# An attention stage laid out transposed, with its matmuls in array tiles and four new instruction orders

## The chip, the cores and the metric

One core of a Trainium2 chip runs the whole program. Its engines are TensorE (PE; its weight loads are listed as PEld), VectorE (DVE), ScalarE (ACT), GpSimd (POOL) and SyncE (SP, which here only issues DMAs). The metric is the device time of one execution in microseconds, as the median of several runs.

## The reference

Sixteen sequences of 128 tokens, width 512, all fp32, pass through two layers: a state-space layer with a feed-forward block whose weights come from a table, then attention over compressed latents with a mixture of experts behind it. The change lies in the attention:

```
x = layernorm(h)
cq = rmsnorm(x @ Wcq) * g_q                 # 192 wide
ckv = rmsnorm(x @ Wckv) * g_kv              # 128 wide
q = [cq @ Wdq, rope(cq @ Wdqr)]             # 16 heads of 32 + 64
k = [ckv @ Wdk, rope(x @ Wkr)]              # the 64 rotated are shared by the heads
o = softmax(q @ k.T / sqrt(96)) @ (ckv @ Wdv)
h = h + o @ Wo
```

Behind it each token is normalized again, a router of 64 experts picks four, and its row is scattered to slots in DRAM, from which the last stage reads.

## The kernel before, in words

Each engine runs an instruction list of its own, and semaphores tie the lists together. Stages are divided by barriers. Attention goes over eight pairs of sequences (j = 0 to 7; p = 0, 1 in a pair); pairs 1 to 6 are a hardware loop on each engine. Two rings of four PSUM banks each serve the results that ScalarE takes (banks 0 to 3) and those that VectorE takes (4 to 7). Routing of pair j - 1 and the latents of pair j + 1 run inside pair j; the scatters of pair j - 2 too, on POOL, and POOL waits at L707 until they have landed before it lets go of xr.

In a pair TensorE makes, for each sequence with its 128 tokens on the partitions of the output, three query products of 512 columns (a matmul over 128 rows of the latent, L1104, and one over its other 64, L1105), keys (L1108) and values (L1110). VectorE rotates the rope part (L1890 to L1894) and copies the keys (L1897). TensorE transposes queries and keys head by head (L1120, recorded as L766, as all transposes are), 64 in a pair, and ScalarE copies them to qT and kT with a head's 96 values on the partitions. `HEAD_STEPS` (L379) sets the order from there: S, scores of four heads (L1144) into one bank, for which VectorE takes the maximum (L1909, L1910) and ScalarE the exponential with the row sum (L1467); T, transposes of the four (L1151); V, the product with the values (L1159) into a tile with tokens on the partitions; and X, C, L, the next pair's transposed x, latents (L1078) and transposed latents. Then VectorE divides by the row sums (L1929), the result is transposed (L1169) and projected with Wo (L1175). Routing turns the normalized rows (`route_turn`, L1180), VectorE copies them (L1962), logits follow (L1193), and places (L1201).

## Time and profile before

| what | value |
|---|---|
| median of three runs | 1739.6 us (1737.7 to 1741.88) |
| the profiled execution | 1726.4 us, its span 1724.6 us |
| TensorE busy | 1577.4 us (91%) |
| TensorE weight loads busy | 1111.6 us (64%) |
| VectorE busy | 826.6 us (48%) |
| ScalarE busy | 637.5 us (37%) |
| POOL busy | 418.1 us (24%) |
| mean granted TensorE clock | 0.919 |

Busy shares are means over stages that differ. Matmuls are pipelined, so busy time of TensorE holds overlap. An fp32 matmul leaves two records of MATMUL, a transpose one. The profiled execution is 13.2 us shorter than the median of the timed ones.

### The profile page before, as it was taken

To read this page: it belongs to the slowest core of one execution; us is meant where nothing else is said; L and a number is where in the kernel's file an instruction comes from. 1 tells how busy PE (TensorE), PEld (TensorE's weight loads), DVE (VectorE), ACT (ScalarE), POOL (GpSimd) and SP (SyncE) were. 2 spreads that over 40 slices of the span, in tenths; PEclk is the share of its full clock that TensorE was granted. 3 is DMA by queue.
4 is the path that set the end of the run, shared out by engine and by line. 5 is a ranking of instruction groups with operands and counts; after the bars stand their busy time and mean duration, and the time that the engine had idled before them with its cause. 6 is when DMAs were issued, how large, how long until landed. Compare 5 with 4: busy or idle time off the path is not lost.

```text
span 1724.6 us, 27002 instructions
## 1 busy us (share of the span) xinstructions
PE 1577.4 (91%) x8944; PEld 1111.6 (64%) x8944; DVE 826.6 (48%) x1671; ACT 637.5 (37%) x1496; POOL 418.1 (24%) x500
## 2 busy tenths in 40 slices
PE   5989999699999999799999999999965999999998
PEld 3545555487878878556856757658654866666677
DVE  5578897453313121335555555655544433232255
ACT  5666776233111111143643534535412322222121
POOL 3456775100000000001041431422435012112110
PEclk8688998699999999879998899998976999999999
DMA  4434444000000000310010100000001258888964
GB/s 168 165 100 134 144 145 61 6 1 1 0 1 1 1 1 1 109 79 1 2 50 1 48 31 10 24 11 7 10 6 63 76 151 250 265 245 257 271 195 138
DMA packets 68020, 139.07 MB, mean 81 GB/s; under 512 B 19136, under 2 KB 19648, under 8 KB 67136
## 3 DMA queue, kind: packets, MB, share of 16 engines
q1 hardware_dynamic: 53568, 112.51, 20.1%
q0 software_dynamic: 14336, 25.13, 6.1%
q8 instruction: 59, 0.97, 0.2%
q14 instruction: 57, 0.47, 0.1%
HBM read 99.09 MB, written 47.02 MB: 85 GB/s over the span
## 4 chain that ended last, share of the span: by engine, by line
PE 62%; issue 7%; POOL 4%; DVE 4%; ACT 2%; DMA 1%; POOLq 1%; DVEq 0%; SPq 0%; ACTq 0%
PE psum L927 37%; PE psum L766 6%; PE psum L1159 3%; PE psum L1175 3%; PE psum L971 3%; PE psum L1144 2%; PE psum L986 2%; POOL slots_x L704 2%; POOL slots_meta L704 1%; PE psum L1105 1%; PE psum L1104 1%; PE psum L1193 1%; PE psum L1078 1%; DMA rb<-in_rb 1%; DMA slots_meta<-meta,islot 1%
## 5 line engine op out<-in xcount | busy, mean ns | idle before, releaser
L1782 DVE TENSOR_TENSOR sg<-sg,psum 128x512 f32<-128x512 f32 (+1 forms) x76 | 52.3, 688 | 353.8 <-PE psum L927 353.6
L1378 ACT ACTIVATE sg<-psum 128x512 f32<-128x512 f32 (+1 forms) x76 | 45.5, 599 | 278.1 <-PE psum L927 278.1
L1261 ACT ACTIVATE qt<-mb,lutb,lutd 128x832 f32<-128x832 uint8 x140 | 142.3, 1070 | 5.0 <-DVE wreg L1574 3.6
L927 PE MATMUL psum<-xhi,whi 128*128 128x512 f32 (+1 forms) x352 | 140.3, 399 | 1.8 <-DVE xlo L1751 1.5
L927 PE MATMUL psum<-xhi,wlo 128*128 128x512 f32 (+1 forms) x352 | 139.6, 397 | 0.0
L927 PE MATMUL psum<-xlo,whi 128*128 128x512 f32 (+1 forms) x352 | 139.3, 396 | 0.0
L1242 ACT ACTIVATE hhi<-sg 128x512 fp32r<-128x512 f32 (+1 forms) x76 | 48.0, 632 | 197.1 <-DVE sg L1782 197.1
L1467 ACT ACTIVATE pb<-psum,nmx 128x128 f32<-128x128 f32 x256 | 90.1, 390 | 66.6 <-DVE nmx L1910 66.6
L927 PE MATMUL psum<-xhiS,shi 128*128 128x512 f32 x256 | 104.7, 409 | 1.6 <-DVE xlo L1751 1.5
L927 PE MATMUL psum<-xlo,shi 128*128 128x512 f32 x256 | 101.1, 395 | 0.0
L927 PE MATMUL psum<-xhiS,slo 128*128 128x512 f32 x256 | 100.9, 394 | 0.0
L661 POOL TENSOR_SCALAR veps<-mv 128x1 f32<-128x1 f32 x32 | 9.4, 293 | 366.8 <-DVE mv L1711 325.0
L694 POOL TENSOR_SCALAR veps<-mv 128x1 f32<-128x1 f32 x32 | 6.1, 191 | 375.5 <-DVE mv L1843 314.3
L853 PEld LDWEIGHTS psum<-xg,lg 64*64 64x64 f32 x2048 | 73.9, 151 | 32.8 <-issue 21.0
L835 PE MATMUL psum<-segr,cst 128*128 128x512 f32 x128 | 78.1, 697 | 17.2 <-ACT lg L1274 15.6
L1574 DVE COPY_PREDICATED qt<-psum,qt 128x832 f32<-128x832 uint8 x80 | 85.9, 1088 | 6.9 <-ACT qt L1261 2.6
L679 POOL DMA_INDIRECT acc<-yE,xix x32 | 50.2, 1569 | 142.5 <-DMA acc<-yE,xix 136.6
L853 PE MATMUL psum<-xg,lg 64*64 64x16 f32 x2048 | 83.0, 218 | 0.2
L873 PE MATMUL psum<-owT,yT 128*128 128x512 f32 x128 | 80.0, 782 | 1.6 <-ACT yT L1242 1.6
L927 PEld LDWEIGHTS psum<-xhi,whi 128*128 128x128 f32 (+1 forms) x352 | 65.8, 187 | 19.4 <-DVE xlo L1751 3.5
L927 PEld LDWEIGHTS psum<-xhi,wlo 128*128 128x128 f32 (+1 forms) x352 | 65.8, 187 | 16.8
L927 PEld LDWEIGHTS psum<-xlo,whi 128*128 128x128 f32 (+1 forms) x352 | 66.0, 187 | 16.4
(253 smaller groups left out, 3511.1 us busy)
## 6 DMA issues: line engine op xcount, KB each, us to landing
wE<-in_wexp SPq DMA_DIRECT2D x32, 1024.0 KB, 7.6
wE<-in_wexp SPq DMA_DIRECT2D x32, 512.0 KB, 5.2
acc<-zrow SPq DMA_DIRECT2D x33, 256.0 KB, 5.1
qi<-in_lutidx SPq DMA_DIRECT2D x20, 416.0 KB, 3.7
slots_x<-zrow SPq DMA_DIRECT2D x32, 256.0 KB, 4.5
xgE<-slots_x SPq DMA_DIRECT2D x32, 256.0 KB, 4.8
wE<-acc SPq DMA_DIRECT2D x32, 256.0 KB, 3.9
wreg<-in_shw SPq DMA_DIRECT2D x1, 4096.0 KB, 12.4
```

What stands on the lines that cost most here:

```text
L704: e.indirect_dma_start(dst, bass.IndirectOffsetOnAxis(ap=islot[:, p, k:k + 1], axis=0), src, None, bounds_check=E * CAP - 1, oob_is_err=Fa ...
L766: return e.transpose(dst, src, ident[0:w, 0:w])
L835: e.matmul(a_bank(("S", i, g)), cst[:, C_GT:C_GT + P], segr[:, g, :, :].rearrange("p a b -> p (a b)"), start=True, stop=True).then_inc(act ...
L853: t = e.matmul(psum[z, 4 + i % 2, c:c + HP], lg[z, g, h, :], xg[z, i % 2, c:c + HP], start=True, stop=True)
L873: t = e.matmul(ps, yT[:, k, :], owT[:, k, :], start=k == 0, stop=k == KD - 1)
L927: t = e.matmul(out, lhs[x], rhs[y], start=first and n == 0, stop=last and n == 2)
L971: t = e.matmul(ps[r], xgT[:, h, k, r], wE[:, h, x, 0:2 * D].rearrange("p (c k n) -> p k c n", c=2, k=KD)[:, k], start=k == 0, stop=k == KD ...
L1159: t = e.matmul(ob_ps[p][:, c:c + HD], pT[:, p, g % 2, h * P:(h + 1) * P], va[:, p, c:c + HD], start=True, stop=True)
L1261: e.activation(qt[:, t - 1, :] if t else wreg[:, chunk(n)], mb0[:, n % 2, :], ACT.Identity, scale=lutd[:, t:t + 1], bias=lutb[:, 2 * t:2 * ...
L1467: t = e.activation(pb[:, p, g % 2, h * P:(h + 1) * P], ps[:, h * P:(h + 1) * P], ACT.Exp, bias=nmx[:, p, hh:hh + 1], scale=SC, accum_out=r ...
L1574: e.copy_predicated(table(t), mask(b).bitcast(U8), table(u)).then_inc(sel_done, 1)
L1782: tt(sg[0:m, f % 2, :], sg[0:m, f % 2, :], ps[0:m, :], ALU.mult).then_inc(h_ready, 1)
```

## The change

Everything between the second and the third barrier is written anew; the other stages stay.

- **Transposed projections.** Both sequences of a pair sit side by side as 256 columns. Query and key weights are the stationary operand, so that queries and keys come out with their values on the partitions, four heads of 32 in a group: QN, KN (plain), QR (rope, in two halves of 32), KR (the rotated keys, repeated four times on the partitions by `turn_keys` and four transposes). The rope weights are reordered on the host to match, and a transposed table of cosines and sines is loaded (turnT, 128 KB). The transposes of queries and keys are gone.
- **Padded query weights.** The second part of the latent (64 rows) and of wdq are filled with zeros to 128 rows.
- **Tiles.** A score is the sum of three matmuls over 32 rows; four heads lie on the four groups of 32 partitions and write four different banks (0 to 3), which hold all 16 heads of one sequence. The product with the values is now made transposed, 32 columns of values stationary and the 128 probabilities moving, with four heads on the four groups of 32 output partitions.
- **Row sums spread by POOL.** The output is transposed, so the reciprocal row sums are spread by POOL to 128x512, transposed by TensorE (`turn_sums`), copied by ScalarE, and multiplied by VectorE (`normalize`).
- **Where work went.** The scale of the scores is folded into gqb once. The copy of the turned routed rows moves from VectorE to ScalarE. The sum of rope's two products is VectorE's, as before. POOL's wait for landed scatters moves by a pair (`release`), and each pair has islot, meta and xr of its own parity.
- **Orders.** All loops are unrolled. Beside banks 0 to 3, ScalarE's results have banks 4 and 5, VectorE's 6 and 7. With i = j - 1 and n = j + 1 the lists are:

```
TensorE: scores(j,0) turn_sums(i,1) weigh(i,1) values(j,0) values(j,1) project_o(i,1) turn_p(j,0,0)
 latents(n,0) turn_p(j,0,1) latents(n,1) turn_p(j,0,2) turn_p(j,0,3) scores(j,1) route_turn(i) turn_sums(j,0)
 weigh(j,0) turn_latents(n) route_logits(i) turn_p(j,1,0) rope_queries(n,0) plain_queries(n,0)
 rope_queries(n,1) rope_queries(n,2) rope_keys(n) plain_keys(n,0) rope_queries(n,3) turn_p(j,1,1)
 plain_keys(n,1) project_o(j,0) plain_queries(n,1) route_places(i) turn_p(j,1,2) turn_p(j,1,3) turn_x(j+2)
VectorE: maxima(j,0,0) maxima(j,0,1) normalize(i,1) maxima(j,0,2) route_slots(j-2) maxima(j,0,3) add_o(i,1)
 route_stats(i) latents(n) invert_sums(j,0) route_x(i) turn_keys(n) norm_x(j+2) maxima(j,1,0)
 norm_latents(n) normalize(j,0) maxima(j,1,1) maxima(j,1,2) route_take(i) maxima(j,1,3) turn_queries(n,0)
 route_max(i) turn_queries(n,1) turn_queries(n,2) route_choose(i) turn_queries(n,3) add_o(j,0)
 invert_sums(j,1) norm_stats(j+3) route_take_places(i)
ScalarE: sums(i,1) softmax(j,0,0) values(j,0) softmax(j,0,1) values(j,1) softmax(j,0,2) p(j,0,0) softmax(j,0,3)
 p(j,0,1) p(j,0,2) mean_squares(n) p(j,0,3) routed(i) sums(j,0) softmax(j,1,0) latents(n) softmax(j,1,1)
 p(j,1,0) QN softmax(j,1,2) KR KN softmax(j,1,3) p(j,1,1) KN route_exp(i) QN p(j,1,2) p(j,1,3) x(j+2)
POOL: release(j-3) powers_route(i) spread_sums(j,0) powers_latents(n) scatter(j-2,0) spread_sums(j,1)
 scatter(j-2,1) powers_x(j+3)
```

The diff, cut to its core:

```diff
+            e.memset(qcT[QL - P:P, 1, :], 0.0).then_inc(pad_ready, 1)
+            e.wait_ge(pad_ready, 1)
+            e.memset(wdq[QL - P:P, 1, :], 0.0).then_inc(pad_ready, 1)
...
+            def spread_sums(j, p):
+                if ok(j):
+                    e.wait_ge(ri_ready, 2 * j + p + 1)
+                    if j or p:
+                        e.wait_ge(act_full, A_D + da_at["U", (2 * j + p - 1) // 2, (p + 1) % 2] + 1)
+                    e.tensor_copy(rrep[:].rearrange("p (h w) -> p h w", w=HD),
+                                  ri[:, p, :].unsqueeze(2).to_broadcast([P, H1, HD])).then_inc(rrep_ready, 1)
...
-                W(scattered, 32 * 2 * TOPK * (i + 1))
-                e.sem_inc(xr_free, 1)
...
+            def release(i):
+                if ok(i):
+                    e.wait_ge(scattered, 32 * 2 * TOPK * (i + 1))
+                    e.sem_inc(xr_free, 1)
...
+            def queries(out, c):
+                e.matmul(out, wdq[:, 0, c:c + P], qcT[:, 0, :], start=True, stop=False)
+                return e.matmul(out, wdq[:, 1, c:c + P], qcT[:, 1, :], start=False, stop=True)
...
+            def rope_queries(n, g):
+                if ok(n):
+                    if n == 0 and g == 0:
+                        e.wait_ge(ld_d, 16 * 7)
+                        e.wait_ge(pad_ready, 2)
+                    copied(("TL", n, 0))
+                    ps = v_bank(("R", n, g))
+                    for r in range(2):
+                        t = queries(ps[:, r * 2 * P:(r + 1) * 2 * P], (1 + r) * D + g * P)
...
+            def plain_queries(n, c):
+                if ok(n):
+                    ps = a_bank(("QN", n, c))
+                    for g in range(2):
+                        t = queries(ps[:, g * 2 * P:(g + 1) * 2 * P], (2 * c + g) * P)
+                    t.then_inc(act_full, 1)
...
-                        z = slice(c * D, (c + 1) * D)
-                        e.matmul(ps, qct[:, p, 0:P], wdq[:, 0, z], start=True, stop=False)
-                        e.matmul(ps, qct[0:QL - P, p, P:2 * P], wdq[0:QL - P, 1, z],
-                                 start=False, stop=True).then_inc(full, 1)
...
-                            for h in range(4):
-                                t = turn(ps[0:HQ, h * P:(h + 1) * P], src[:, p, 4 * g + h, :])
...
+            def scores(j, p):
+                if ok(j):
...
+                    if j or p:
+                        e.wait_ge(s_free, 4 * (2 * j + p))
+                    z = slice(p * P, (p + 1) * P)
+                    for g in range(4):
+                        for c, (q, k) in enumerate(((QN[:, g, z], KN[:, g, z]), (QR[:, g, 0, z], KR[:, 0, z]), (QR[:, g, 1, z], KR[:, 1, z]))):
+                            for b in range(4):
+                                r = slice(32 * b, 32 * b + 32)
+                                t = e.matmul(psum[:, b, g * P:(g + 1) * P], q[r], k[r], start=c == 0, stop=c == 2)
+                    t.then_inc(s_full, 1)
...
-                            for h in range(4):
-                                t = e.matmul(ps[:, h * P:(h + 1) * P], qT[:, p, 4 * g + h, :], kT[:, p, 4 * g + h, :],
-                                             start=True, stop=True)
-                            t.then_inc(act_full, 1)
...
+            def weigh(j, p):
+                    copied(("T", j, p, 3))
+                    o = v_bank(("O", j, p))
+                    for g in range(4):
+                        z = slice(g * P, (g + 1) * P)
+                        for b in range(4):
+                            c = (4 * g + b) * HD
+                            t = e.matmul(o[32 * b:32 * b + 32, z], va[:, p, c:c + HD], PT[:, b, z], start=True, stop=True)
+                    t.then_inc(dve_full, 1)
...
+            def turn_sums(j, p):
+                if ok(j):
+                    e.wait_ge(rrep_ready, 2 * j + p + 1)
+                    u = a_bank(("U", j, p))
+                    for g in range(4):
+                        t = turn(u[:, g * P:(g + 1) * P], rrep[:, g * P:(g + 1) * P])
+                    t.then_inc(act_full, 1)
...
+            def softmax(j, p, b):
+                if ok(j):
+                    e.wait_ge(mx_ready, 4 * (2 * j + p) + b + 1)
+                    for g in range(4):
+                        z, h = slice(g * P, (g + 1) * P), 4 * g + b
+                        t = e.activation(pb[:, b, z], psum[:, b, z], ACT.Exp, bias=nmx[:, p, b, g:g + 1],
+                                         accum_out=rs[:, p, h:h + 1])
+                    t.then_inc(s_free, 1)
...
+            def copy_routed(i, p):
+                if ok(i):
+                    if i:
+                        e.wait_ge(slot_ready, i)
+                    give(copy(x3T[:, p, :, :].rearrange("p a b -> p (a b)"), a_bank(("RT", i, p))))
...
+            def turn_keys(n):
+                if ok(n):
+                    for p in range(2):
+                        tt(rt1[:, p, :], lat[:, p, 320:384], cos, ALU.mult)
+                        tt(rt2[:, p, 0:HR], lat[:, p, 320 + HR:384], sin[:, 0:HR], ALU.mult)
+                        t = tt(rt2[:, p, HR:RD], lat[:, p, 320:320 + HR], sin[:, HR:RD], ALU.mult)
+                    link(t)
+                    link(tt(rt1[:], rt1[:], rt2[:], ALU.add))
+                    for p in range(2):
+                        t = e.tensor_copy(krep[:, p, :, :].rearrange("p r (c d) -> p r c d", c=4),
+                                          rt1[:, p, :].rearrange("p (r d) -> p r d", r=2).unsqueeze(2).to_broadcast([P, 2, 4, HR]))
+                    link(t)
...
+            def turn_queries(n, g):
+                if ok(n):
+                    ps = v_bank(("R", n, g))
+                    tt(rA[:, g % 2, :, :].rearrange("p r (s t) -> p (r s) t", s=2), ps.rearrange("p (a t) -> p a t", a=4),
+                       cosT.unsqueeze(1).to_broadcast([P, 4, P]), ALU.mult)
+                    half = [ps[:, r * 2 * P:(r + 1) * 2 * P].rearrange("p (s t) -> p s t", s=2) for r in range(2)]
+                    dst = [rB[:, g % 2, r, :].rearrange("p (s t) -> p s t", s=2) for r in range(2)]
+                    stt_(dst[0], half[1], -1.0, sinT.unsqueeze(1).to_broadcast([P, 2, P]), ALU.mult, ALU.mult)
...
+                    link(tt(QR[:, g, :, :], rA[:, g % 2, :, :], rB[:, g % 2, :, :], ALU.add))
...
+            def maxima(j, p, b):
+                if ok(j):
+                    e.wait_ge(s_full, 2 * j + p + 1)
+                    e.tensor_reduce(nmx[:, p, b, :], psum[:, b, :].rearrange("p (h w) -> p h w", w=P), AX.X, ALU.max,
+                                    negate=True).then_inc(mx_ready, 1)
...
+            def invert_sums(j, p):
+                if ok(j):
+                    e.wait_ge(s_free, 4 * (2 * j + p + 1))
+                    e.reciprocal(ri[:, p, :], rs[:, p, :]).then_inc(ri_ready, 1)
...
+            def normalize(j, p):
+                if ok(j):
+                    o = v_bank(("O", j, p))
+                    e.wait_ge(act_free, A_D + da_at["U", j, p] + 1 + CREDIT)
+                    link(tt(oT[:, p, :, :].rearrange("p a b -> p (a b)"), o, rinv[:], ALU.mult))
...
```

## Rows read from the trace of the kernel before

**Rows 1.** Busy time by stretch: us, busy us by engine (instructions), clock, DMA.
```profile
711.00:766.00 55.00, 43.34 (x135) 21.03 (x135) 22.02 (x50) 13.71 (x36) 5.03 (x12) 0.72 0.42 147
766.00:1263.00 497.00, 469.48 (x2556) 339.79 (x2554) 276.70 (x711) 234.26 (x859) 126.80 (x176) 0.93 0.05 17
1263.00:1310.00 47.00, 15.92 (x50) 9.82 (x48) 18.97 (x63) 3.39 (x8) 19.50 (x26) 0.61 0.09 26
```

**Rows 2.** Busy time by stretch: one full period of attention.
```profile
892.40:961.30 68.90, 63.31 (x323) 45.04 (x322) 38.15 (x100) 28.84 (x108) 19.64 (x28) 0.90 0.08 30
```

**Rows 3.** TensorE in order of time, same period: start, us, what, idle before.
```profile
889.61 1.92 PE L766 MATMUL psum<-cst,ka 128*96 128x128 f32 x16 [0.15 <-issue]
...
892.24 3.74 PE L1144 MATMUL psum<-wreg 96*128 96x128 f32 x32
895.82 5.33 PE L1078 MATMUL psum<-wq,xT 128*128 128x384 f32 x16
...
908.63 3.65 PE L1193 MATMUL psum<-wreg,x3T 128*128 128x64 f32 x16 [3.08 <-DVE x3T L1962]
...
920.71 2.03 PE L1159 MATMUL psum<-va,pT 128*128 128x32 f32 x16
...
930.61 7.10 PE L1175 MATMUL psum<-wo,qa 128*128 128x512 f32 x16
...
941.66 1.13 PE L1104 MATMUL psum<-wdq,xa 128*128 128x512 f32 x2
942.72 1.12 PE L1105 MATMUL psum<-wdq,xa 64*128 64x512 f32 x2
943.77 1.13 PE L1108 MATMUL psum<-wdkv,xa 128*128 128x512 f32 x2
```

**Rows 4.** Busy time by stretch, 6 us inside that period.
```profile
907.00:913.00 6.00, 4.37 (x21) 4.40 (x21) 3.36 (x8) 3.72 (x19) 0.00 (x0) 0.53 0.00 0
```

**Rows 5.** Groups of instructions, TensorE, 1399.19 to 1400.9: busy, mean ns.
```profile
L971 PE MATMUL psum<-wE,xgT 128*64 128x256 f32 x16 | 1.9, 379 | 0.0
```

**Rows 6.** Groups of instructions, TensorE, 203.32 to 204.32.
```profile
L853 PE MATMUL psum<-xg,lg 64*64 64x16 f32 x32 | 1.1, 207 | 0.0
```

**Rows 7.** VectorE in order of time, two rope blocks.
```profile
947.54 0.69 DVE L1890 TENSOR_TENSOR rt<-psum,cst 128x512 f32<-128x512 f32 x1 [0.17 <-issue]
948.14 0.42 DVE L1891 TENSOR_TENSOR rt<-psum,cst 128x256 f32<-128x256 f32 x1
...
950.24 0.69 DVE L1890 TENSOR_TENSOR rt<-psum,cst 128x512 f32<-128x512 f32 x1 [0.42 <-DVE qa L1894]
```

**Rows 8.** Groups of instructions, VectorE, the period of rows 2.
```profile
L1909 DVE TENSOR_REDUCE mx<-psum 128x4 f32<-128x512 f32 x8 | 5.5, 690 | 7.0 <-PE psum L1144 6.8
```

**Rows 9.** ScalarE in order of time, same period.
```profile
894.63 0.37 ACT L1467 ACTIVATE pb<-psum,nmx 128x128 f32<-128x128 f32 x1 [1.26 <-DVE nmx L1910]
...
899.79 0.46 ACT L1467 ACTIVATE pb<-psum,nmx 128x128 f32<-128x128 f32 x1
...
954.47 4.96 ACT L1242 ACTIVATE wreg<-psum 96x512 f32<-96x512 f32 x10
```

**Rows 10.** Groups of instructions, POOL, 0 to 330.
```profile
L595 POOL TENSOR_TENSOR segr<-small,cst 128x512 f32<-128x512 f32 x64 | 65.9, 1044 | 7.1 <-ACT small L1242 6.8
```

**Rows 11.** TensorE in order of time, head of attention.
```profile
733.50 2.05 PE L1104 MATMUL psum<-wdq,xa 128*128 128x512 f32 x2 [0.67 <-ACT xa L1242]
```

**Rows 12.** The chain of waits, end of attention: start, us, what.
```profile
1293.41 0.97 POOL slots_x L704
...
1294.68 2.09 DMA slots_meta<-meta,islot
...
1296.89 9.22 POOLq L332
```

**Rows 13.** TensorE in order of time, tail of attention.
```profile
1263.07 8.47 PE L1175 MATMUL psum<-wo,qa 128*128 128x512 f32 x16
```

**Rows 14.** POOL in order of time, tail of attention.
```profile
1275.42 1.07 POOL L704 DMA_INDIRECT slots_x<-xr,islot  x1 [0.18 <-issue]
```

More of the change, by code:

```diff
@@ L750, in _ @@
+            s = Steps(pool_step, base)
+            for j in range(-3, NP + 1):
+                i, n = j - 1, j + 1
+                release(j - 3)
+                powers_route(s, i)
+                spread_sums(j, 0)
+                powers_latents(s, n)
+                scatter(j - 2, 0)
+                spread_sums(j, 1)
+                scatter(j - 2, 1)
+                powers_x(s, j + 3)
+            base = s.now()
             barrier(e, 3)
@@ new lines, in values, with rope_keys @@
+            def values(j, p):
+                if ok(j):
+                    copied(("TL", j, 1))
+                    e.matmul(a_bank(("V", j, p)), qcT[:, 2, p * P:(p + 1) * P], wdkv[:, D:2 * D],
+                             start=True, stop=True).then_inc(act_full, 1)
+            def rope_keys(n):
+                if ok(n):
+                    e.wait_ge(kr_ready, n + 1)
+                    ps = a_bank(("KR", n))
+                    for r in range(2):
+                        for p in range(2):
+                            t = turn(ps[:, (2 * r + p) * P:(2 * r + p + 1) * P], krep[:, p, r, :])
+                    t.then_inc(act_full, 1)
@@ L1219, in _, with route_turn, route_logits @@
-            route_logits(rv, got)
-            route_places(rv, B // 2 - 1)
+            def route_turn(i, p):
+                if ok(i):
+                    x = (xr, xr_last)[i % 2]
+                    e.wait_ge(x3_ready, 2 * i + p + 1)
+                    ps = a_bank(("RT", i, p))
+                    for k in range(KD):
+                        t = turn(ps[:, k * P:(k + 1) * P], x[:, p, k * P:(k + 1) * P])
+                    t.then_inc(act_full, 1)
+            def route_logits(i):
+                if ok(i):
+                    if i == 0:
+                        e.wait_ge(ld_r, 32)
+                    copied(("RT", i, 1))
+                    ps = v_bank(("RL", i))
+                    for p in range(2):
+                        for k in range(KD):
+                            t = e.matmul(ps[:, p * E:(p + 1) * E], x3T[:, p, k, :], rwT[:, k, :], start=k == 0, stop=k == KD - 1)
+                    t.then_inc(dve_full, 1)
@@ L1980, in route_choose @@
                     link(t)
-                else:
                     for p in range(2):
@@ new lines, in _ @@
+            for j in range(-3, NP + 2):
+                i, n = j - 1, j + 1
+                maxima(j, 0, 0)
+                maxima(j, 0, 1)
+                normalize(i, 1)
+                maxima(j, 0, 2)
+                route_slots(j - 2)
+                maxima(j, 0, 3)
+                add_o(i, 1)
+                route_stats(i)
+                latents(n, 0)
+                latents(n, 1)
+                invert_sums(j, 0)
+                route_x(i)
+                turn_keys(n)
+                norm_x(j + 2)
+                maxima(j, 1, 0)
+                norm_latents(n)
+                normalize(j, 0)
+                maxima(j, 1, 1)
+                maxima(j, 1, 2)
+                route_take(i)
+                maxima(j, 1, 3)
+                turn_queries(n, 0)
+                route_max(i)
+                turn_queries(n, 1)
+                turn_queries(n, 2)
+                route_choose(i)
+                turn_queries(n, 3)
+                add_o(j, 0)
+                invert_sums(j, 1)
+                norm_stats(j + 3)
+                route_take_places(i)
@@ L2040, in _ @@
+            base = stc[0].now()
             barrier(e, 3)
```

769 lines of the change are left out of this document (348 added, 421 removed).

## The prediction, as it was made before the changed kernel ran

> **What bounds the kernel now.** I read first the busy time by stretch [rows 1]. Attention is the stretch from 711 to 1310 us: a head of 55 us, eight pairs of sequences in 497 us, a tail of 47 us. In the middle TensorE is busy 469 of 497 us, VectorE 277, ScalarE 234, POOL 127: TensorE is the bound. One full period [rows 2] lasts 68.9 us, with TensorE busy 63.3 and a mean clock of 0.90. TensorE's own order of time [rows 3] then prices each kind of work at the full clock. A merged row ends with a tail in which the next one runs already (the scores' row of 3.74 us is followed after 3.58), so I count from start to start. A transpose takes 0.11 us (16 in 1.75). Each other fp32 matmul leaves two records; a score matmul takes 0.22 us (16 in 3.6), a latent one 0.65 (8 in 5.16), an output projection 0.87 (8 in 6.95), a weigh matmul with 32 columns moved still 0.22 (8 in 1.87). A query product is a matmul over 128 rows and one over 64, 1.06 and 1.05 us each.
>
> With the counts in the code, one pair costs at full clock: 126 transposes 13.9, latents 5.2, 12 query matmuls 12.6, four of keys and values 3.7, 32 score matmuls 7.2, 32 weigh 7.0, output projection 7.0, eight router logits 1.9 (the row shows 3.65 at half clock), four places 0.9. The sum is 59.4, so 9.5 us of the period are something else: 5.6 us idle, and the rest the lower clock. The clearest place: TensorE waits 3.08 us for x3T, the copy of the routed rows [rows 3], and in the window behind it the granted clock is 0.53 [rows 4], that is mostly the 1.2 GHz level instead of 2.4.
>
> **TensorE, part by part.** (1) The 64 transposes of queries and keys go, since projections now come out transposed: -7.0 us; four transposes of the rotated keys come: +0.4. The transposes of the normalized output become transposes of the spread sums, eight either way. So 66 transposes, 7.3. (2) Query products: 24 matmuls of 256 columns with all 128 rows, 24 x 0.44 = 10.5 (half of 0.87 each), against 12.6. The gain of 2.1 is the padding: beside a 64-row matmul each one takes 1.05 instead of 0.87 [rows 3]. Keys and values: 4 x 0.44 + 2 x 0.87 = 3.5. (3) Scores: 96 matmuls, each on 32 rows, four in a row on different row groups and PSUM banks. If four run together, 24 x 0.22 = 5.3. If none do, 96 x 0.22 = 21.1. No row shows four row groups. The nearest: with two column groups, 16 records (8 matmuls of 256 columns) occupy 1.9 us [rows 5], where one at a time would take 8 x 0.44 = 3.5; with row and column halves both alternating, 32 records take 1.1 us [rows 6], 34 ns each, so issue is no worse than 192 x 0.034 = 6.5. I take 5.6. (4) Weigh: 32 matmuls in four column groups, 8 x 0.22 = 1.8 together, 7.0 in series; two column groups are shown together, so 1.9. (5) Latents 5.2, output projection 7.0, logits 1.9, places 0.9 stay. (6) Going into scores and out, into weigh and out, eight changes of shape a pair at the 0.18 that a 64-row neighbour costs: 1.4. Sum: 7.3 + 10.5 + 3.5 + 5.6 + 1.9 + 5.2 + 7.0 + 1.9 + 0.9 + 1.4 = 45.2 us a pair, for 59.4.
>
> The Trainium skill, in TensorE: Matmul & The Clock Gate, Part 3 (Measured speedup), gives 3.07 times for four row tiles, not four. By that the scores would be 96 x 0.22 / 3.07 = 6.9 us, an estimate from that page, and the total some 9 us longer; no run here shows it yet.
>
> **The other engines.** VectorE is busy 38.2 us in the period [rows 2]. Two key copies, two key broadcasts and two copies of routed rows go, 6 x 0.69 [rows 8], and eight small scalings; small broadcasts come. That leaves about 35. It waits for itself between dependent steps: a rope block, two operations of 0.69 and two of 0.42, is 2.22 us busy and repeats every 2.70 [rows 7]; that factor gives 41 to 42 us of occupancy. The rope sum stays in it. ScalarE is busy 28.8; 32 exponentials stay, 0.34 us each from the first to the last of 16 in a row, and 32 copies of 512 become 21 at 0.50 [rows 9]: about 24. POOL issues 16 scatters a pair at 1.27 us [rows 12], 20.4, plus powers of some 6 and, new, two spreads of 512 elements at 1.04 [rows 10]: 28.5. None reaches 45.
>
> **Does the order let TensorE run?** I followed the four lists by hand with these prices, from scores(j,0) at 0. TensorE is unbroken to scores(j,1) at 16.5: the first softmax groups end at 5.3, 7.2, 9.1 and 11.9, and output projection and latents lie between. route_turn's x3_ready comes at 17.7, before its turn at 19.3, so the 3 us wait goes, since ScalarE makes that copy now. turn_latents waits 1.1 us for norm_latents, at 22.7. VectorE ends the last rope block at 43.9, TensorE is ready for the next scores at 46.0, VectorE ends its list at 48.5 while the next maximum is due at 48.8. POOL's second half scatter ends some 10 us into the next pair and powers_route is due at 12.6: cover of two us only. If it is gone, route_x, and behind it turn_keys, norm_x and maxima(j,1,0) on VectorE, come late and scores(j,1) is read late. So 46 is the floor; the 9.5 us of idle and clock of before on top of 45.2 would give 54.7. I take 50, since the one long wait is gone but VectorE is only 2 us behind in several places.
>
> **The sum.** Head: projections start at 733.50 after the loads, and at 2.05 us each they run at half the clock [rows 11]; then come 64 transposes. These 7 us go, queries cost 2 to 4 less, and one more load of 128 KB comes in front: 10 us less, between 5 and 14. Middle: before, 497 us. After: a first period without routing, P - 8; six of P; a last one of softmax, sums and weigh until the last output projection starts, 31. That is 7P + 23, 373 at P = 50. Tail: before, the output projections at 1263.07 [rows 13], scatters of the last but one pair from 1275.42 [rows 14], one every 1.27 us, and then a POOL drain of 9.22 us on which the barrier waits [rows 12]. The wait for landing goes from this place but the drain waits alike; 16 issues stay. I take 0, at best -4 since one of the two projections is already done. Feed-forward stages: nothing changed in them; unrolled loops remove branches, not priced. The change of time is 7P + 23 - 497 - 10 = 7P - 484: at P = 50, -134 us. From the profiled execution's 1726.4 this is 1592; that execution lies 13.2 below the median of 1739.6, and against that median I predict 1606.
>
> **Rivals.** A. VectorE becomes the bound. For it: 42 us of occupancy, PSUM given only two banks to its results, so that rope products wait for rope blocks; and low-clock windows where TensorE waits. Against: it idled 30.7 of 68.9 us before [rows 2]. P = 58, -78 us, 1662. The Trainium skill, in TensorEngine Tiling (Array Packing), PSUM Bottleneck, says that emptying PSUM may become the bottleneck once tiling made TensorE fast; that is this case. B. Row groups do not run together: scores 21.1, P = 50 + 15.5 = 65.5, -25 us, 1714. Against: rows 6, where row and column differ. C, slower: each change of row group drains the array at the 0.18 of the 64-row neighbour [rows 3]. Scores are then 96 x 0.40 = 38.4, P = 50 + 32.8 = 82.8, +96 us, 1836. It decides from P = 69.1, scores over 24.7 us a pair or 0.26 each. Against it: 34 ns for each record in rows 6. The Trainium skill, in TensorEngine Tiling (Array Packing), Key Properties, says that a change of tiling mode drains but a change of tile does not; by it C falls. D. The orders fit without loss, P = 46: -162, 1578. E. The tiles do nothing and nothing else moves either, within 3.5 us: no mechanism here gives it.
>
> **How the numbers follow.** The forecast, P from 47 to 54.7, has 0.60: 1585 to 1639. A (to P = 62) has 0.21, B 0.09, C 0.04, D and below 0.05, no change 0.01. The range from 1576 to 1668 holds the forecast, D down to P = 45.7 and A up to P = 59, leaving 0.19 out. Under 0.2% (3.5 us) a measurement of this kernel can't be told from no change. Faster 0.95, same 0.01, slower 0.04.
>
> **What would show it.** Right: 96 score matmuls of a pair in about 5.6 us, starting four together; weigh in about 2; a period near 50; VectorE over 80% busy in it; no clock window at half in the periods; first scores near 756. Wrong: score records one after another 0.1 us apart (B), gaps at each of them (C), TensorE waiting for rope_ready, lat_ready or x3_ready every period (A).

## The result, and the profile after

The changed kernel takes 1553.2 us in the median of four runs (1551.9 to 1554.6), the kernel before 1740.7 (1737.7 to 1746.1): a ratio of 0.893, 95% interval [0.889, 0.897]. That is 187 us less, where 134 less (1606 us) was forecast, and below the low end of the range, 1576. Some executions of a kernel run in a slower state of the chip; medians, ranges and ratios here and below leave them out. The profiled execution took 1551.9 us with a span of 1550.0. Before, it was 1726.4, so the two profiled executions differ by 174.5 us.

Busy time by stretch, kernel after (us, busy us of TensorE, its weight loads, VectorE, ScalarE and POOL with their instructions, granted clock, DMA): head, middle from the first scores, tail, and one period. It answers to [rows 1, 2]. The last row goes from the first score matmul of one pair to that of the next.

```profile
711.00:749.70 38.70, 25.40 (x99) 19.05 (x99) 21.60 (x53) 7.08 (x19) 6.97 (x16) 0.78 0.59 212
749.70:1093.00 343.30, 331.89 (x3371) 252.60 (x3371) 238.53 (x619) 197.29 (x762) 136.19 (x187) 1.00 0.07 25
1093.00:1137.00 44.00, 11.39 (x45) 8.77 (x44) 16.98 (x60) 4.20 (x9) 25.29 (x33) 0.56 0.14 46
879.81:925.17 45.36, 44.58 (x439) 34.17 (x438) 33.42 (x91) 25.53 (x99) 22.48 (x31) 1.00 0.14 48
```

The last row matters most: a period is 45.4 us for 68.9, TensorE is busy 98% of it, and its clock is 1.00, the 2.4 GHz level. In the second row it never leaves that level, for 343 us. VectorE is busy 33.4 of 45.4, 74% and not over 80% as expected, so it did not become the bound.

TensorE in order of time, same period of the kernel after (start, us, what; idle before it in brackets). Counted from start to start, as in [rows 3]:

```profile
879.81 2.96 PE L1184 MATMUL psum<-wreg 32*128 32x128 f32 x96
882.70 0.66 PE L782 MATMUL psum<-cst,rrep 128*128 128x128 f32 x4
883.29 1.08 PE L1204 MATMUL psum<-wreg,va 128*32 128x128 f32 x32
884.30 1.99 PE L1160 MATMUL psum<-wdkv,qcT 128*128 128x512 f32 x4
886.12 3.60 PE L1220 MATMUL psum<-wo,oT 128*128 128x512 f32 x8
889.55 0.60 PE L782 MATMUL psum<-cst,pb 128*128 128x128 f32 x4
...
900.94 0.63 PE L782 MATMUL psum<-cst,rrep 128*128 128x128 f32 x4 [0.40 <-ACT x3T L1311]
...
905.51 0.60 PE L1127 MATMUL psum<-qcT,wdq 128*128 128x256 f32 x2
905.94 0.59 PE L1128 MATMUL psum<-qcT,wdq 128*128 128x256 f32 x2
```

Forty-eight score matmuls (96 records) take 2.89 us, 5.8 a pair. The 16 weigh matmuls take 1.01, 2.0 a pair. A query matmul of 256 columns takes 0.43. The wait of 3.08 us for x3T is now 0.40.

The following splits the 174.5 us by start times in both traces. Head, to the first scores: 766.00 to 749.70, 16.3 less. Middle, to the last output projection: 497.1 to 341.8 us, 155.2 less. Tail, from there to the first transpose of the next stage: 47.0 (1263.07 to 1310.09) to 44.1 (1091.53 to 1135.64), 2.9 less. The sum is 174.4, so nothing moved behind it.

A period of before can be split too, into work, idle time and clock. The stretch of [rows 2] is not quite a period: it ends 2.3 us before the next pair's scores, and the full period of that pair, 71.3 us, is the longest of these five. Busy time by stretch, kernel before, five periods from scores to scores:

```profile
825.23:892.24 67.01, 63.11 (x344) 44.84 (x343) 38.82 (x101) 31.26 (x113) 15.10 (x23) 0.95 0.06 21
892.24:963.57 71.33, 65.74 (x345) 47.47 (x344) 39.08 (x101) 31.11 (x113) 21.46 (x30) 0.90 0.09 31
963.57:1032.45 68.88, 64.65 (x344) 46.42 (x343) 39.01 (x101) 30.99 (x113) 20.41 (x29) 0.93 0.08 28
1032.45:1099.66 67.21, 62.99 (x344) 44.80 (x343) 39.07 (x101) 31.11 (x113) 20.45 (x29) 0.95 0.05 19
1099.66:1168.55 68.89, 64.65 (x344) 46.43 (x343) 39.05 (x101) 31.10 (x113) 20.45 (x29) 0.93 0.04 13
```

The mean period is 68.7 us. TensorE is idle 343.32 - 321.14 = 22.2 us in five, 4.4 a period. The share of the clock that is missing, times the length of each row, is 23.5 us in five, 4.7 a period. That leaves 59.5 us of work at full clock. After, idle time is 0.8, lost clock 0 and work 44.6. So of 23.3 us a period, 14.9 are work, 3.7 idle time and 4.7 clock. Most of the gain is transposes that are gone, padding, and tiles that run together; over a third is that TensorE hardly waits and no longer runs slowly. No run takes out the transposed projections, the unrolled loops or ScalarE's copy of the routed rows alone, so their shares are not shown apart.

### The profile page after: what moved, and what is told of

Its sections match the earlier page's. It is cut to its first block, busy times and chain, and to the rows that moved or that the text cites. A ratio compares the mean times of both kernels' runs of the same rounds, so it can differ in the third digit from the quotient of the medians.

```text
span 1550.0 us, 25646 instructions
## 1 busy us (share of the span) xinstructions
PE 1415.5 (91%) x9712; PEld 1020.7 (66%) x9712; DVE 785.3 (51%) x1576; ACT 594.3 (38%) x1384; POOL 432.8 (28%) x518
## 4 chain that ended last, share of the span: by engine, by line
PE 69%; issue 2%; DVE 2%; ACT 2%; POOL 1%; POOLq 1%; DMA 1%; SPq 0%; DVEq 0%; ACTq 0%
PE psum L943 41%; PE psum L782 5%; PE psum L987 4%; PE psum L1220 3%; PE psum L1127 3%; PE psum L1128 3%; PE psum L1184 2%; PE psum L1109 2%; PE psum L1002 2%; POOLq L346 1%; PE psum L1154 1%; PE psum L1160 1%; PE psum L1204 1%; DMA rb<-in_rb 1%; PE psum L1240 1%
## 5 line engine op out<-in xcount | busy, mean ns | idle before, releaser
L1447 ACT ACTIVATE sg<-psum 128x512 f32<-128x512 f32 (+1 forms) x76 | 45.4, 598 | 277.1 <-PE psum L943 277.1
L671 POOL TENSOR_SCALAR veps<-mv 128x1 f32<-128x1 f32 x32 | 8.9, 277 | 365.8 <-DVE mv L1818 320.1
L1311 ACT ACTIVATE wreg<-psum 128x512 f32<-128x512 f32 x104 | 61.3, 599 | 111.9 <-PE psum L1128 54.1
L1895 DVE TENSOR_TENSOR hlo<-sg,hhi 128x512 fp32r<-128x512 f32 (+1 forms) x76 | 52.7, 693 | 48.0 <-ACT hhi L1311 43.3
```

Source lines behind the costliest of these rows:

```text
L1311: return e.activation(dst, src, ACT.Copy)
L1895: tt(hlo[0:m, f % 2, :], sg[0:m, f % 2, :], hhi[0:m, f % 2, :], ALU.subtract).then_inc(hT_ready, 1)
```

## The experiments

The working theory: TensorE's work at full clock sets the period; it is small because neighbouring tiles run together, and the clock stays up because nothing interrupts TensorE. All edits but three are to the changed kernel. Its median, 1553.2 us, is what they are compared with where nothing else is said; they ran on several chips, and the kernel before, which ran beside each, had medians from 1737 to 1748 us there.

**Row groups in series.**

```diff
-                    for g in range(4):
-                        for c, (q, k) in enumerate(...):
-                            for b in range(4):
+                    for b in range(4):
+                        for g in range(4):
+                            for c, (q, k) in enumerate(...):
```

> The changed kernel with the same 96 score matmuls a pair, in another order: all twelve of one row group before the next group, instead of four different groups in turn. Theory (neighbours in different row groups run together, and that is where the scores' 5.8 us come from): the scores cost 96 x 0.22 = 21.1 us a pair instead of 5.8, the period goes from 45.35 to 60.7, eight pairs cost 122 us, 1675 us. Rival (the scores are cheap because a 32-row matmul is cheap in any order): no change, 1553.

Measured: 1769.1 us (1765.4 to 1772.2), 1.7% slower than the kernel before, ratio 1.017 [1.013, 1.022]. Busy time by stretch: one period of 71.6 us, the first 3 us of its scores, and 10 us inside them. Below that, two of its rows in TensorE's order of time.

```profile
1104.17:1175.77 71.60, 71.26 (x440) 59.49 (x439) 32.73 (x87) 25.92 (x99) 22.30 (x31) 0.81 0.06 19
1104.17:1107.17 3.00, 3.00 (x30) 3.00 (x30) 0.36 (x2) 0.71 (x2) 2.39 (x3) 1.00 0.32 114
1108.00:1118.00 10.00, 10.00 (x60) 10.00 (x59) 0.00 (x0) 0.00 (x0) 4.99 (x8) 0.54 0.11 41
```

```profile
1104.17 14.66 PE L1184 MATMUL psum<-wreg 32*128 32x128 f32 x96
1119.81 1.94 PE L1204 MATMUL psum<-wreg,va 128*32 128x128 f32 x32
```

At first the records of one row group start 0.11 us apart, 0.22 us a matmul as the theory said; where one group ends, the next begins beside it, so that 30 records fit into the first 3 us. But 4.6 us into these scores the granted clock falls to the 1.2 GHz level, with TensorE almost never idle: 71.26 busy of 71.60. Eight periods of 71.6 for the expected 60.7 are 87 of the 94 us by which 1675 was missed. The order of the loops decides, and it decides the clock too. What in the order does it is narrowed down only in part: in this edit the PSUM bank changes with the row group, and the three matmuls of one sum come one behind the other. In the next run neither plays a part: its matmuls write one bank, and each sum is one matmul.

**Column groups in series.** The same exchange of g and b in the weigh loop.

> The changed kernel with the same 32 weigh matmuls a pair, all four of one column group before the next group. Theory (neighbours in different column groups run together): 32 x 0.22 = 7.0 us a pair instead of 2.0, so eight pairs cost 40 us, 1593. Rival (order does not matter): no change, 1553.

Measured: 1573.0 us (1572.2 to 1575.0), ratio 0.904 [0.901, 0.908] to before, 20 us slower than the changed kernel and half of what was expected. TensorE in order of time, one weigh of 16 matmuls, and busy time of a period:

```profile
961.08 2.46 PE L1204 MATMUL psum<-wreg,va 128*32 128x128 f32 x32
```

```profile
956.13:1004.15 48.02, 47.28 (x439) 36.91 (x438) 33.40 (x89) 25.80 (x99) 22.49 (x30) 1.00 0.11 37
```

The row grows from 1.08 to 2.46 us, 0.15 a matmul on average, not 0.22. The period grows by 2.7. The theory holds, and the single starts in the trace show what the sum left out: the first four and the last four of the 32 records start singly, 0.11 us apart, which is 0.22 a matmul; those between start in pairs at the same distance. So two neighbouring column groups run side by side for half of their four matmuls. With the twelve matmuls of a row group less of the series is hidden in this way.

**No padding.**

```diff
-                return e.matmul(out, wdq[:, 1, c:c + P], qcT[:, 1, :], start=False, stop=True)
+                return e.matmul(out, wdq[0:QL - P, 1, c:c + P], qcT[0:QL - P, 1, :], start=False, stop=True)
```

> The changed kernel without the padding: the second matmul of each of the 12 query products a pair runs over 64 rows again. If each matmul beside a 64-row one costs 0.18 us more, as between 0.87 and 1.05 in the kernel before, whatever its columns: 24 x 0.18 = 4.3 us a pair, 1588. If the price goes with the columns (256 here, 512 there): 0.09 each, 2.2 us a pair, 1571. Rival, padding is worth nothing here: 1553.

Measured: 1598.4 us (1594.9 to 1606.3), ratio 0.918 [0.914, 0.922] to before. TensorE in order of time in a period, then busy time of that period and of the head:

```profile
942.48 0.70 PE L1127 MATMUL psum<-qcT,wdq 128*128 128x256 f32 x2
943.11 0.70 PE L1128 MATMUL psum<-qcT,wdq 64*128 64x256 f32 x2
943.74 0.70 PE L1127 MATMUL psum<-qcT,wdq 128*128 128x256 f32 x2
```

```profile
932.38:982.35 49.97, 49.20 (x439) 32.12 (x439) 33.51 (x89) 25.58 (x99) 22.50 (x30) 1.00 0.12 42
736.50:770.10 33.60, 33.58 (x68) 16.87 (x68) 9.82 (x20) 3.62 (x7) 1.50 (x4) 0.50 0.20 85
```

Each matmul now takes 0.63 for 0.43, 0.2 more, and at 512 columns in the kernel before it was 0.18. So the price is fixed and does not go with the columns: a period is 49.97 for 45.36, 4.6 us or 0.19 a matmul. The middle is 33.8 us longer (1145.78 - 770.15 for 341.8), most of it seven periods at 4.6. The last row gives the rest: with a 64-row matmul in every query product, the clock of the head stays at half for 33.6 us of unbroken work, and the first scores start at 770.1, 20.4 us late. Together these are 54.2 of the 54.5 us by which the two profiled executions differ. The medians differ by 45: the profiled execution is the slowest of the five, 8 us above their median, and no trace shows where the others saved this.

**Padding alone, in the kernel before.** The same edit the other way round, with the added rows of the weights zero.

> The kernel before with the padding of the query weights alone: the second of the two matmuls of each of the 6 query products a pair has 128 rows instead of 64, the added ones zero. By rows 3, 12 x 0.18 = 2.1 us a pair less on TensorE, 17 us in all, 1723. Rival, the time is given back at a wait behind it: no change, 1740.

Measured: 1724.0 us (1714.5 to 1739.2, 10 runs), ratio 0.992 [0.988, 0.997]: 13 us less than the 1737.0 beside it, where 17 were expected. Busy time by stretch, from the rise of the clock in the head to the first scores, then the middle:

```profile
740.30:760.17 19.87, 19.87 (x100) 12.60 (x99) 10.57 (x20) 9.31 (x20) 0.00 (x0) 1.00 0.14 61
760.17:1258.85 498.68, 461.04 (x2556) 350.19 (x2555) 276.86 (x711) 234.38 (x859) 126.56 (x176) 0.92 0.05 17
```

The gain is mostly not where it was expected. In the head the clock rises at 740.3 instead of 750.4, and from the first query product to the first scores it takes 24.2 us (735.99 to 760.17) for 32.5, 8.3 less. That leaves some 5 of the 13 us for the middle, where 15 had been counted. Between the two profiled executions, which lie closer together than the medians (1722.8 and 1726.4), the middle gains nothing, 498.7 us for 497.1: TensorE is busy 8.5 us less (461.0 for the 469.5 of [rows 1]) and idle 10 us more. So in the periods the rival was largely right, the time was given back at waits. In the changed kernel, where TensorE alone sets the period, padding pays in each.

**Less work for TensorE.** One matmul of four stays in latents and output projection, so this kernel leaves three terms of four out of these sums.

> The changed kernel with one of four matmuls left in the latent product and in the output projection of each half (their sums are cut to the first 128 terms): TensorE does 6 x 0.65 + 6 x 0.87 = 9.1 us less a pair. Theory, TensorE alone sets the period: 36.2 us, eight pairs save 73, 1480. Rival, VectorE would be the bound at the 41.5 us of occupancy of the prediction: seven periods shrink by 3.9 only, about 1523.

Measured: 1524.2 us (1524.0 to 1526.8), the number of the rival. Busy time of one period:

```profile
913.72:955.08 41.36, 36.29 (x416) 29.41 (x415) 33.19 (x90) 25.86 (x99) 22.49 (x31) 1.00 0.13 46
```

TensorE's work fell to 36.3 as computed, but the period only to 41.4. So TensorE alone sets it in the changed kernel, and with 9 us less work no longer does. Nor does VectorE, as the rival had it. VectorE's waits, same period (engine, line, for what: us in total, times, longest):

```profile
DVE rA L2000 <- PE psum L1127: 1.7, 2, 0.8
DVE nmx L2013 <- PE psum L1183: 1.6, 1, 1.6
DVE lgt L2054 <- PE psum L1238: 0.6, 1, 0.6
...
DVE oT L2025 <- PE psum L1203: 0.3, 1, 0.3
```

It waits 4.2 us for TensorE, which in its turn waits 5.1 for others, mostly VectorE. Neither is full: the two engines wait for each other at the hand-overs. That these waits set the 41.4 us is read from the trace; no run removes one of them. VectorE's occupancy is at most 41.4 - 4.2 = 37 us, where 41 to 42 were predicted. That 1523 was met is a coincidence.

**A gap for TensorE, long and short.** Extra copies on ScalarE ahead of the copy of the routed rows, one waiting for the other.

```diff
                 copy_p(j, 0, 3)
+                if ok(j):
+                    for k in range(10):   # 5 in the short one
+                        e.activation(idle_a[:], wo[:, 0, :], ACT.Copy).then_inc(idled, 1)
+                        e.wait_ge(idled, 10 * j + k + 1)
                 copy_routed(i, 0)
```

> The changed kernel with ten extra ScalarE copies, one after another, in each pair ahead of the copy of the routed rows, some 6.5 us. ScalarE was idle 1.6 us there, so TensorE stands idle some 5 us in each period. If an idle gap costs only itself: 8 x 5 = 40 us, 1593. Theory, the gap also drops the granted clock, as behind the 3.08 us wait in rows 3 and 4 of the kernel before: some 4 to 7 us more a period, 1625 to 1650, with a stretch at half the clock behind each gap.

> The changed kernel with five extra ScalarE copies in each pair instead of ten, so a TensorE gap of some 2 us a period instead of 5.3. If a gap of this size costs only itself: 8 x 2 = 16 us, 1569. If the clock falls behind it as behind the long one, where half-clock stretches cost as much again as the gaps: some 4 us a period, 1585 or more.

Ten copies: 1613.6 us (1609.7 to 1614.5), ratio 0.929 [0.922, 0.937]. That lies between what the gap alone would give and what the theory gave. Five copies: 1570.7 us (1569.9 to 1573.7), ratio 0.905 [0.899, 0.910], the number of the gap alone. Busy time by stretch, two neighbouring periods with the long gap, then its middle from the first scores to the last output projection:

```profile
901.68:953.14 51.46, 45.84 (x440) 35.01 (x439) 33.40 (x91) 32.00 (x109) 22.46 (x31) 0.97 0.12 42
953.14:1007.74 54.60, 48.98 (x440) 37.94 (x439) 33.44 (x91) 31.97 (x109) 22.51 (x31) 0.91 0.10 37
752.00:1153.60 401.60, 354.44 (x3368) 271.48 (x3367) 237.14 (x615) 248.29 (x842) 134.87 (x185) 0.92 0.06 21
```

and with the short one:

```profile
857.28:904.11 46.83, 44.52 (x439) 34.13 (x438) 33.40 (x89) 28.57 (x104) 22.48 (x30) 1.00 0.13 47
904.11:952.56 48.45, 46.13 (x439) 35.49 (x439) 33.40 (x89) 28.82 (x104) 22.48 (x30) 0.96 0.12 43
```

The long gap is 5.28 us in six periods and 3.3 and 4.0 in the first and last; the short one is 1.97, 0.40 of it there already. The middle with long gaps takes 401.6 us for 341.8. TensorE is busy 354.4 in it, 24 us more than the 330.4 of the changed kernel for the same work, and idle 36 us more. So 36 us are the gaps and 24 the clock, 1.2 to 4.4 a period in the two rows above. With short gaps the same stretches give 10.5 us of idle time and 7.9 of clock. The expectation for a gap that costs only itself, 16 us, was near the total by luck: it counted the gaps too long and the clock at nothing. The short gap costs 1.5 us in a period where the clock holds and 3.1 where it falls; both occur in one execution. So a wait of 2 us lowers the clock in some periods only, and one of 5 costs two thirds as much again.

**Filling the gap of the kernel before.** While TensorE waits for x3T it runs work with no use: 24 transposes in one run, three matmuls of 512 columns in another.

```diff
-                W(dve_free, got["x3"] + 1 + CREDIT)
                 n, ps = fill(rv, dve_free, 4)
+                for k in range(24):
+                    turn(ps[:, 0:P], ident[:])
+                W(dve_free, got["x3"] + 1 + CREDIT)
```

> The kernel before with 24 extra transposes (2.6 us) in each period just where TensorE waits 3.08 us for the copy of the routed rows, their result overwritten. Theory, the wait drops the granted clock: with the wait filled the clock stays at the full level there, the router logits take 1.9 instead of 3.65 us and the weigh matmuls behind them their full speed, some 4 us less in each of seven periods: 28 us, 1712 against 1740. Rival, the clock falls for another reason, or the time is given back: no change, or slower by up to 18 us (2.6 x 7).

> The kernel before with the same 3 us wait filled by three matmuls of 128x128 with 512 columns (2.6 us at full clock) in place of the 24 transposes of the earlier run. There the clock fell to half at 913.9 although TensorE had not been idle since 894.4, right behind logits of 64 columns and weigh matmuls of 32, and came back as the output projection began. Theory, narrow work and idle time count alike for the clock: wide work in the gap holds it there, 3 to 5 us less a period, 1710. Rival, what is in the gap does not matter, the clock falls at the narrow matmuls all the same: 1727 as with the transposes.

Transposes: 1726.5 us (1719.1 to 1738.7, eight runs), ratio 0.995 [0.990, 1.000] to the kernel before. Wide matmuls: 1724.3 (1718.6 to 1730.5), ratio 0.990 [0.983, 0.997]. Both save less than the 28 and 30 us expected. Busy time by stretch, four periods with the transposes, from scores to scores:

```profile
894.42:969.91 75.49, 73.61 (x368) 54.84 (x367) 38.91 (x101) 31.28 (x113) 21.28 (x30) 0.84 0.08 29
969.91:1035.23 65.32, 62.31 (x368) 44.11 (x367) 39.07 (x101) 30.88 (x113) 20.50 (x29) 1.00 0.08 30
1035.23:1106.31 71.08, 68.67 (x368) 49.76 (x367) 39.10 (x101) 30.96 (x113) 20.52 (x29) 0.90 0.05 18
1106.31:1171.76 65.45, 62.38 (x368) 44.11 (x367) 39.08 (x101) 30.88 (x113) 20.46 (x29) 1.00 0.04 14
```

Two periods now keep the full clock and take 65.4 us, 2.6 of them filling. Two others lose it, one of them for 24 us, longer than any period of before. In the first row it falls at 913.8. TensorE in order of time there:

```profile
910.43 1.97 PE L1195 MATMUL psum<-wreg,x3T 128*128 128x64 f32 x16
912.24 2.14 PE L1159 MATMUL psum<-va,pT 128*128 128x32 f32 x16
914.18 3.76 PE L1144 MATMUL psum<-wreg 96*128 96x128 f32 x16
```

TensorE had not been idle since 894 (19.32 of the 19.40 us to 913.82 are busy), and the fall comes behind matmuls of 64 and 32 columns. So the wait is one cause. Narrow work looks like another: with the wide filling the clock fell in the same period, at 909.5, behind the same two kinds of matmul and after 0.3 us of idle time in 19.5, again for 24 us. No run here widens these matmuls alone. The clock loss from the second pair's first scores to the last output projection, summed over stretches of 2 us (the missing share times 2), is 32.7 us before, 22.7 with transposes and 20.5 with wide matmuls. These runs do not decide between the two fillings.

**The tail.** The chain of waits of the changed kernel at the end of attention, and VectorE in order of time:

```profile
1109.88 21.78 POOLq L346
```

```profile
1131.80 0.69 DVE L1817 BATCH_NORM_STATS2 stat<-hres 128x6 f32<-128x512 f32 x1 [13.77 <-POOLq L346]
```

VectorE has done the last routing at 1118.0 and waits for POOL's scatters of the last but one pair and their drain. The first try moves those 16 behind the barrier, where those of the last pair stand anyway. The second does the same with another order behind it:

```diff
                 for q in range(G4):
                     powers_x(q, q)
                 if experts:
-                    scatter(NP - 1, 0)
-                    scatter(NP - 1, 1)
+                    scatter(NP - 2, 0)
+                    scatter(NP - 2, 1)
...
                         if f < G4 and not last:
                             powers_x(G4 * (g + 1) + f, f)
+                        if experts and first and f < 2:
+                            scatter(NP - 1, f)
```

> The changed kernel with the 16 scatters of the last but one pair issued behind the barrier, ahead of those of the last pair. In the changed kernel VectorE's last routing step ends at 1118.0 and then waits 13.8 us for POOL's scatters and their drain. Theory, POOL sets the end of the stage: the barrier comes 13 us earlier, 1540. Rival, the time is given back behind it, since POOL's powers for the next group now stand behind 32 scatters instead of 16: 1553 or a little above.

> The changed kernel with the 16 scatters of the last but one pair behind the barrier, as in the run before that moved them, but the powers for the next group no longer behind all 32: 16 scatters, powers of sequence 0, 8 scatters, powers of sequence 1, 8 scatters. There the stage ended 13.4 us earlier, and 18.9 us of VectorE waiting for POOL's powers at 1171 gave 10.6 us of it back on TensorE. Theory, that order alone gave it back: all 13 us now stay, 1540. Rival, the expert weights or rows that wait for the last scatter come late instead: 1550.

First: 1551.1 us (1548.1 to 1554.8), so at most 2 us are left of 13. VectorE and TensorE behind its barrier:

```profile
1171.23 0.55 DVE L1827 TENSOR_SCALAR xn<-hres,mv,rstd 128x512 f32<-128x512 f32 x1 [18.94 <-POOL rstd L673]
```

```profile
1174.41 0.80 PE L947 MATMUL psum<-shi,hhi 128*128 128x512 f32 x1 [10.55 <-DVE slo L1815]
```

The barrier came earlier by 13.4 us: 30.7 for 44.1 from the last output projection to the next stage. But two small powers on POOL stood behind 32 scatters, VectorE waited 18.9 us for them, and TensorE 10.6 for VectorE. That was the rival. With the powers between the scatters the wait is gone. The time is 1540.0 us (1538.3 to 1541.6), beside a second set of runs of the changed kernel on the same chip:

> The changed kernel itself once more, so that the runs beside it are compared on one chip: 1551 to 1555.

The changed kernel took 1552.7 us (1551.0 to 1554.7) there. So the order alone had given it back, and 12.7 us are kept.

**The best version.** Two more edits, then the filling in the head made longer:

> The same, with two more edits: two of the eight scatters that POOL issues behind the last row sums go ahead of them into its idle 3.9 us, so that the powers of the last pair come 2.5 us earlier, and 28 transposes with no use fill TensorE's wait of 6 to 8 us for the first latents, so that the clock has risen when the first query products start at 736 (they run at the half level up to some 740). 2.5 + 1.5 us less: 1536. Rival, neither is on the path that sets the end: 1540 as without them.

> The best version with seven matmuls of 512 columns (6.1 us) in place of the 28 transposes in the head, which ended after 3.2 us and left 3.7 us idle, so that the clock fell again until 740.3. Now the wait is filled, the query products run at the full level from the start: 2.3 us less, 1536 against 1538.4. Rival: the clock is at half until 740 as before, 1538.

First form: 1538.4 us (1535.6 to 1539.1), 1.6 us below the run beside it, less than can be told. In its trace the tail is 2.5 us shorter (28.1 for 30.6), but the transposes ran at full clock, took 3.2 us and left 3.7 idle, and the clock was back at half when the queries began. Second form: 1536.5 us (1535.0 to 1537.1), ratio to before 0.881 [0.875, 0.887], on another chip. TensorE in its head:

```profile
728.25 6.17 PE L1123 MATMUL psum<-xT,cst 128*128 128x512 f32 x14
735.39 0.88 PE L788 MATMUL psum<-cst,lat 128*128 128x128 f32 x6 [0.97 <-DVE lat L2003]
736.99 0.67 PE L1137 MATMUL psum<-qcT,wdq 128*128 128x256 f32 x2 [0.72 <-ACT qcT L1321]
```

The query products run at full clock from the first one. This is the fastest kernel of the case, some 16 us under the changed one. Nearly all of that is the tail; what the two later edits add is in the traces, but the times do not clearly tell it.

## Why the prediction was right or wrong

Direction, mechanism and the work were right; the allowance on top of the work was wrong, and a constant that was added at the end.

- **The step that failed: "I take 50".** The work was put at 45.2 us a pair and the order followed gave 46. Measured: 44.6 busy, 45.35 a period. The 4 us on top, about half of the idle time and lost clock of before, did not come: idle time is 0.8 and the clock never falls. That is 7 x 4.65 = 32.6 us of the miss. The runs show what the allowance stood for. Each period of before has a wait for x3T of 1.3 to 3.1 us and weigh matmuls of 32 columns; the changed kernel has a wait of 0.4 there and weighs in tiles. Putting the wait back (the gaps) or serializing the tiles (the row groups) brought the lost clock back, and filling the wait in the kernel before took only a third of it away. So the term belonged to events that the change removes, and was to be dropped, not halved. The router's matmuls of 64 columns stayed, and in this order they did not lower the clock.
- **The head.** It was put at 10 us and measured 16.3, 6.3 more. Missing was that padded products let the clock rise to its full level, at 736.7 where it had been 750.4. Padding alone took 8.3 us off the head of the kernel before, where 2 to 4 were counted for the queries, and the run without padding shows the other side, half clock up to 773.9.
- **The tail.** It was put at 0, at best -4, and measured -2.9. **First and last period** were mis-sized by 1.4 the other way: 341.8, where 7P + 23 gives 340.4 at P = 45.35.
- **From profile to median.** 13.2 us were added because the profiled execution of before lay that far under the median. But that is scatter of the kernel before: in 13 of its runs on one chip it took 1722.8 to 1747.1 us, and its periods in one trace range from 67.0 to 71.3. The changed kernel has no such lows, takes 1551.9 to 1554.6, and its profiled execution lies 1.4 under its median. This makes 11.8 us of the miss.
- These make 32.6 + 6.3 + 2.9 - 1.4 + 11.8 = 52.2 of the 52.8 us between 1606 and 1553.2; the rest is rounding.
- **The terms of the work held.** Scores 5.6 predicted, 5.8 measured; weigh 1.9 and 2.0; queries 10.5 and 24 x 0.43 = 10.4. The eight changes of shape, put at 0.18 each, show as 0.15 where four transposes stand behind the scores (0.59 for 0.44) and as less elsewhere; that fits the 0.6 us between 45.2 and 44.6. One input was right by luck: the 68.9 us of [rows 2] is not a period, but the mean of five is 68.7. The Trainium skill's 3.07 times for four row tiles (TensorE: Matmul & The Clock Gate, Part 3 (Measured speedup)) would have made the scores 6.9. Here it is 21.1 / 5.8 = 3.6 times, so the measurement differs; the page's figure is for 512 columns, these matmuls have 128.
- **Rival D** (1578, P = 46) was the right case, with 0.05 beside the bound; its time, 25 us too high, was off mostly by the head and by the 13.2. **A** did not come: VectorE waits 8.5 us of a period for TensorE, so it is occupied 36.9 of 45.4, not 41 to 42, and stands close behind, as the run with less work shows. The Trainium skill says in TensorEngine Tiling (Array Packing), PSUM Bottleneck, that emptying PSUM may become the bottleneck; with VectorE busy 33.4 of 45.4 us it did not here. **B** is what happens with the loops in another order, and then it is worse than priced, 71.6 us and not 65.5, since the clock falls too. **C** did not come: a change of row group costs nothing that can be seen, with 30 ns a record across 96 of them (2.89 us). The Trainium skill's statement in TensorEngine Tiling (Array Packing), Key Properties, that a change of tile does not drain, agrees with that row; a change between 128 and 64 rows costs 0.19 a matmul, [rows 3] and the run without padding alike.
- **The POOL cover of 2 us** held: in the full periods POOL stood idle 1.7 to 3.5 us before the powers of the router, so it was never late. POOL set only the tail.

## What to carry to other kernels

Write the work at full clock as one term and what stands on top of it, waits and lost clock, as events with a cause each; when the change removes the causes, drop the term instead of scaling it. Small tiles pay if neighbours in the instruction order sit on different row or column groups, and here the loop order of the scores was worth more than the whole change, 216 us against 187. A saving on an engine that waits for others is largely given back, as the padding was in the periods of the kernel before. Before moving work past a barrier, look for the small operation on the same queue that someone behind it needs.

## What the runs showed of the hardware

- The granted clock falls to the 1.2 GHz level not only behind a wait. It fell 3 to 5 us into nearly all runs of fp32 matmuls on one group of 32 rows after another (rows in series, 71.26 of 71.60 us busy), and behind matmuls of 64 and 32 columns after 19 us with 0.1 us idle (kernel before with transposes, 913.8). With four row groups in turn, the clock stayed at 1.00 for 343 us.
- At the start of the stage, query products with a 64-row matmul in each never raised the clock: it stayed at half through 33.6 us of unbroken work without padding, and in the kernel before and its two filled forms it rose only at 745.7 to 750.4, 2.6 to 4.9 us after the first of the key and value products, which have 128 rows. In the eleven kernels with padding in which it was at half when the queries began, the padded kernel of before among them, it rose 1.6 to 4.6 us after the first query product. Once up, the same 64-row products ran at 1.00 in every period.
- A gap of 1.97 us lowered the clock in four of six periods of one execution; one of 5.28 us did in all six, for 3.4 to 10.2 us.
- fp32 matmuls of 128 columns in a row on one group of 32 rows or 32 columns start 0.22 us apart. The next group starts before the one before it has ended, so that four to a group take 0.15 us each on average.
